# Six gathers first, the sum of first-layer weights on GpSimd, group 0 picked gather by gather, group 2 copied within SBUF

## The diff under test

Before, GpSimd issues 13 gathers in a row and eight more between additions; now it issues the six of groups 0 and 1, adds the two halves of `w0` in two pieces (the DVE did this before), then issues the five of group 2, and the other ten between additions. The rows of group 0 are spread and picked gather by gather, each with a semaphore of its own, and the tripled tile of group 0 is picked straight from the spread rows by a matrix that ScalarE widens. Group 2 is copied from `found` to `x0` within SBUF, one DMA for a gather, and its tripled and shifted tiles are made by TensorE, as those of group 1. The selection matrix is loaded ahead of both halves of `w0`, and `w1` is loaded in part after group 0's gathers and for the rest after group 1's. For the first three subs ScalarE scales four strips of ten in place of five. There are 4 slots of products in place of 3 and 20 warming matmuls in place of 21, and the places of the preparation are listed anew.

```diff
@@ -48,7 +48,10 @@
 AT_ONCE = [P // size for size in GROUP_B]
 GATHERS = [-(-FIELDS // at_once) for at_once in AT_ONCE]
+GATHERED_IN = [[1] * GATHERS[0], [GATHERS[1]], [1] * GATHERS[2]] + [[count - 1, 1] for count in GATHERS[3:]]
 PICKED = 2
+SELECTED = 3
 FIRST_GATHER = [sum(GATHERS[:g]) for g in range(GROUPS + 1)]
...
@@ -87,7 +90,7 @@
 PER_STRIP = 4
 STRIPS = -(-FIELDS // PER_STRIP)
 ALL_STRIPS = SUBS * STRIPS
-BY_ACT = ((0, 2, 4, 6, 8),) * (SUBS - 2) + ((0, 3, 5, 8), (0, 2, 4, 6))
+BY_ACT = ((0, 3, 5, 8),) * 3 + ((0, 2, 4, 6, 8),) * (SUBS - 5) + ((0, 3, 5, 8), (0, 2, 4, 6))
 BY_DVE = tuple(tuple(k for k in range(STRIPS) if k not in of_sub) for of_sub in BY_ACT)
 PRODUCTS = 6
 W1_PIECE = 8
@@ -95,8 +98,8 @@
 W1_BY_POOL = (W1_PIECES - 2, W1_PIECES - 1)
-HIGH_W1_AT = {3: 1, 6: 2, 11: 3, 14: 4}
-LOW_W1_AT = {9: 1, 15: 2}
+HIGH_W1_AT = {1: 0, 4: 1, 7: 2, 11: 3, 14: 4}
+LOW_W1_AT = {3: 0, 9: 1, 15: 2}
 HALF_B = OWN // 2
@@ -107,7 +110,7 @@
 Y_BANKS = 7
-WARM_UP = 21
+WARM_UP = 20
 WARM_PARTS = 1
 WARM_PRODUCTS = 1
 WARM_X1 = 1
@@ -116,36 +119,35 @@
-SPLIT_AT = (None, None, 10, 26, 46)
-PICK_AT = 2
-X0_LOW_AT = 3
-THRICE_AT = 4
-TILES_AT = (4, 6)
-PRODUCTS_AT = (5, 7)
-X0_T_AT = 8
-LAYER0_AT = 9
-GATHERS_AHEAD = FIRST_GATHER[3] + 2
-GATHERS_IN = {(0, 0): 1, (0, 1): 1, (0, 2): 1, (1, 0): 1, (1, 1): 1, (1, 2): 1, (2, 0): 1, (2, 2): 1}
+W0_FIRST = 4
+GATHERS_AHEAD = FIRST_GATHER[2]
+GATHERS_BEHIND = FIRST_GATHER[3]
+GATHERS_IN = {(0, 0): 2, (0, 1): 2, (1, 0): 1, (1, 1): 1, (2, 0): 1, (2, 1): 1, (3, 0): 1, (3, 1): 1}
 W1_BY_POOL_IN = {(1, 0): 0, (1, 1): 1}
 class Plan(NamedTuple):
+    split: int
+    thrice: int
+    tiles: tuple
+    products: tuple
     x0_t: int
-    products: list
-    layer0: list
+    kept: int
+    layer0: tuple
     x1: int
+SPREAD_AT = 1
 PLANS = {
-    (STRIPS, 4): Plan(3, [2, 3, 5, 7], [6, 7, 8, 9], 9),
-    (2 * STRIPS, 4): Plan(8, [8, 10, 12, 14], [11, 13, 15, 17], 18),
+    1: Plan(split=2, thrice=4, tiles=(4, 6), products=(5, 7), x0_t=8, kept=8, layer0=(9, 9), x1=9),
+    2: Plan(split=11, thrice=12, tiles=(13, 14, 15, 16), products=(14, 15, 16, 17), x0_t=12, kept=12,
+            layer0=(18, 18, 19, 19), x1=19),
+    3: Plan(split=28, tiles=(), thrice=None, x0_t=29, kept=30, products=(34, 35, 36, 37), layer0=(36, 37, 38, 39), x1=39),
+    4: Plan(split=48, tiles=(), thrice=None, x0_t=49, kept=50, products=(51, 52, 54, 55), layer0=(53, 54, 56, 57), x1=58),
 }
...
@@ -381,6 +378,10 @@
             return eng.tensor_tensor(x0_diag[:, u % DIAG_SLOTS, :, :], x0_t[:, u:u + 1, :].to_broadcast([P, SUB_B, FG]),
                                      mask[:].rearrange("p (b o) -> p b o", o=1).to_broadcast([P, SUB_B, FG]), ALU.mult)
+        def wait_gathered(eng, g):
+            for part, count in enumerate(GATHERED_IN[g]):
+                eng.wait_ge(gathered[g][part], 16 * count)
         def at_least(eng, s, value):
             if value > 0:
                 eng.wait_ge(s, value)
...
@@ -406,6 +407,14 @@
                                  found[0:rows_of, FIRST_GATHER[g] + begin:FIRST_GATHER[g] + end, :]
                                  ).then_inc(written[g], 16)
+            def move(g):
+                for k in range(GATHERS[g]):
+                    sp.wait_ge(gathered[g][k], 16)
+                    begin, end = AT_ONCE[g] * k, min(AT_ONCE[g] * k + AT_ONCE[g], FIELDS)
+                    sp.dma_start(x0[begin:end, columns_of(g)].rearrange("f (b d) -> f b d", d=D),
+                                 found[0:(end - begin) * GROUP_B[g], FIRST_GATHER[g] + k, :]).then_inc(x0_in[g], 16)
             def read(g):
                 sp.wait_ge(written[g], 48)
...
@@ -433,10 +442,14 @@
             sp.dma_start(mask[:], a["mask"]).then_inc(mask_in, 16)
             sp.dma_start(pick[:], a["pick"]).then_inc(pick_in, 16)
-            sp.wait_ge(gathered[0], 16 * GATHERS[0])
-            for i in range(W1_PIECES):
+            wait_gathered(sp, 0)
+            load_w1(0)
+            wait_gathered(sp, 1)
+            for i in range(1, W1_PIECES):
                 load_w1(i)
-            for g in range(PICKED, GROUPS):
+            for g in range(PICKED, SELECTED):
+                move(g)
+            for g in range(SELECTED, GROUPS):
                 write(g)
                 read(g)
             sp.dma_start(w2[:], a["L0_rec_f2"]).then_inc(w2_in, 16)
@@ -455,10 +468,11 @@
         def _(pool):
             def gather(n):
                 g = max(g for g in range(GROUPS) if FIRST_GATHER[g] <= n)
+                part = max(i for i in range(len(GATHERED_IN[g])) if sum(GATHERED_IN[g][:i]) <= n - FIRST_GATHER[g])
                 pool.indirect_dma_start(
                     out=found[:, n, :], out_offset=None, in_=a["tables"][:, :],
                     in_offset=bass.IndirectOffsetOnAxis(ap=rows[:, n:n + 1], axis=0),
-                ).then_inc(gathered[g], 16)
+                ).then_inc(gathered[g][part], 16)
             def low_w1(i):
                 of = w1_fields(i)
@@ -492,8 +506,13 @@
             pool.wait_ge(rows_ready, 1)
             for n in range(GATHERS_AHEAD):
                 gather(n)
+            pool.wait_ge(w0_in, 32)
+            for tiles in (slice(0, W0_FIRST), slice(W0_FIRST, T0)):
+                pool.tensor_tensor(w0[:, tiles, :], w0[:, tiles, :], w0_mirror[:, tiles, :], ALU.add).then_inc(w0_ready, 1)
+            for n in range(GATHERS_AHEAD, GATHERS_BEHIND):
+                gather(n)
             pool.wait_ge(mask_in, 16)
-            later = GATHERS_AHEAD
+            later = GATHERS_BEHIND
             for u in range(SUBS):
                 if u:
                     pool.wait_ge(x0_t_ready, group_of(u) + 1)
@@ -518,15 +537,17 @@
                 dve.tensor_tensor(w1_lo[:, of, :], w1_raw[:, of, :], w1_hi[:, of, :].bitcast(F32),
                                   ALU.subtract).then_inc(w1_lo_ready, 1)
-            def spread_found(g):
+            def spread_found(g, part):
+                begin, count = sum(GATHERED_IN[g][:part]), GATHERED_IN[g][part]
                 dve.wait_ge(mask_in, 16)
-                dve.wait_ge(gathered[g], 16 * GATHERS[g])
-                at_least(dve, x0_picked, g)
-                shape = [P, GATHERS[g], SUB_B, D]
-                dve.tensor_tensor(spread[:],
-                                  found[:, FIRST_GATHER[g]:FIRST_GATHER[g + 1], :].rearrange("p k (o d) -> p k o d", o=1).to_broadcast(shape),
+                dve.wait_ge(gathered[g][part], 16 * count)
+                at_least(dve, thrice_turned, g)
+                shape = [P, count, SUB_B, D]
+                dve.tensor_tensor(spread[:, begin:begin + count, :, :],
+                                  found[:, FIRST_GATHER[g] + begin:FIRST_GATHER[g] + begin + count, :]
+                                  .rearrange("p k (o d) -> p k o d", o=1).to_broadcast(shape),
                                   mask[:].rearrange("p (k b d) -> p k b d", k=1, d=1).to_broadcast(shape),
                                   ALU.mult).then_inc(spread_ready, 1)
...
@@ -604,39 +625,31 @@
             dve.memset(x0_parts[:].bitcast(F32), 1.0).then_inc(parts_set, 1)
-            dve.wait_ge(w0_in, 32)
-            dve.tensor_tensor(w0[:], w0[:], w0_mirror[:], ALU.add).then_inc(w0_ready, 1)
             dve.wait_ge(select_in, 16)
             dve.tensor_copy(select[:], select_raw[0:PART_ROWS, :]).then_inc(select_ready, 1)
-            spread_found(0)
+            for part in range(GATHERS[0]):
+                spread_found(0, part)
             low_x0(0)
             for i in range(TURNS[0]):
                 products0(0, i)
-            low_w1(0)
             sum_x1(0)
             dve.wait_ge(x0_t_ready, 1)
             diagonal(dve, 0).then_inc(first_diag_ready, 1)
             for q in range(ALL_STRIPS):
-                g, n, plan = prepared_at(q)
                 if q in LOW_W1_AT:
                     low_w1(LOW_W1_AT[q])
-                if q == 1:
-                    spread_found(1)
-                if q == X0_LOW_AT:
-                    low_x0(1)
-                if q in PRODUCTS_AT:
-                    products0(1, PRODUCTS_AT.index(q))
-                if q == STRIPS:
-                    sum_x1(1)
-                if q in SPLIT_AT:
-                    low_x0(SPLIT_AT.index(q))
-                if g is not None:
-                    if n in plan.products:
-                        products0(g, plan.products.index(n))
-                    if n == plan.x1:
-                        low_x1(g)
+                if q == SPREAD_AT:
+                    spread_found(1, 0)
+                for g, plan in PLANS.items():
+                    if q == plan.split + (g < PICKED):
+                        low_x0(g)
+                    if q in plan.products:
+                        products0(g, plan.products.index(q))
+                    if q == plan.x1:
+                        if g >= PICKED:
+                            low_x1(g)
                         sum_x1(g)
```

(114 more changed lines are left out.)

## What the kernel has to compute

```python
e = jnp.stack([tbl_0[ids[:, 0]], ..., tbl_38[ids[:, 38]]], axis=1)   # (512, 39, 16)
x0 = xk = e
outs = []
for W in (f0, f1, f2):            # (39*39, 128), (128*39, 128), (128*39, 128)
    b, f, d = x0.shape
    g = xk.shape[1]
    z = jnp.einsum('bfd,bgd->bfgd', x0, xk).reshape(b, f * g, d)
    cur = jnp.einsum('bpd,pm->bmd', z, W)
    outs.append(cur)
    xk = cur
z = jnp.sum(jnp.concatenate(outs, axis=1), axis=-1)
h = jnp.concatenate([z, dense_ctx], axis=1)
h = jnp.maximum(h @ W_top1 + b_top1, 0.0)
h = jnp.maximum(h @ W_top2 + b_top2, 0.0)
return h @ W_top3
```

## Baseline

| | before |
|---|---|
| time, median of 3 runs | 124.88 us (123.07 to 125.28) |
| profiled execution, its time | 123.32 us |
| span of its slowest core (core 7) | 121.5 us |
| spans of cores 0 to 7 | 112.2, 117.4, 116.0, 116.4, 116.2, 120.9, 119.6, 121.5 us |
| mean granted TensorE clock, cores 0 to 7 | 1.000, 0.941, 0.955, 0.955, 0.985, 0.958, 0.957, 0.930 |
| busy on core 7: PE, DVE, ACT, POOL | 107.0, 76.1, 58.0, 80.6 us |
| one addition on GpSimd, 128x512 | 1365 ns |
| products from SBUF tiles, 117x512 (+1 forms), mean | 1187 ns |
| products from PSUM tiles, 117x256 (+1 forms), mean | 392 ns |
| one gather on GpSimd, mean of 21 | 1015 ns |
| share of the chain that ended last: PE, DVE, DMA | 56%, 15%, 13% |

### Profiler output for the unedited kernel

The page is one execution under the profiler, slowest core; times in us unless marked ns, Lnnn a source line. Parts: engine busy times, 40 slices in busy tenths (PEclk is TensorE's granted clock), DMA queues, the critical chain, the costliest instruction groups (busy, mean ns, idle before and its releaser), DMA issues.

```text
span 121.5 us, 1888 instructions; the slowest of 8 cores (112.2 to 121.5 us)
## 1 busy us (share of the span) xinstructions
PE 107.0 (88%) x578; PEld 79.0 (65%) x578; DVE 76.1 (63%) x206; ACT 58.0 (48%) x192; POOL 80.6 (66%) x78
## 2 busy tenths in 40 slices
PE   3982954999999996897599999989999999999992
PEld 2761733645474463585388888677888888887991
DVE  3005211726878999959949775968957895991010
ACT  0500130136976960678135468964658667712021
POOL 1877771000489999999999999999757959930000
PEclk9999555569999999999959999999999999999999
DMA  0671799217200022700000023799893000000000
GB/s 7 144 221 8 247 262 343 30 47 204 78 3 8 8 21 74 252 6 3 3 0 11 3 21 60 236 302 309 274 337 111 3 0 0 0 0 5 0 0 0
DMA packets 10067, 11.05 MB, mean 91 GB/s; under 512 B 4754, under 2 KB 8655, under 8 KB 9930
## 3 DMA queue, kind: packets, MB, share of 16 engines
q1 hardware_dynamic: 8982, 9.76, 27.0%
q10 hardware_dynamic: 404, 1.02, 2.9%
q0 software_dynamic: 672, 0.17, 1.4%
HBM read 10.75 MB, written 0.19 MB: 90 GB/s over the span
## 4 chain that ended last, share of the span: by engine, by line
PE 56%; DVE 15%; DMA 13%; another core or an unknown queue 5%; issue 5%; SPq 3%; ACTq 1%; ACT 0%; DVEq 0%
PE strip L866 9%; PE strip L884 8%; PE strip L880 8%; PE strip L881 8%; DVE z L554 7%; PE acc L840 6%; DMA w_mirror<-in_w_lower 5%; DVE scaled L587 5%; PE acc L913 4%; DMA shifted<-x_fields 4%; PE strip L897 3%; DMA found<-in_tables,rows 2%; DMA x_fields<-found 1%; DMA ids_sb<-in_ids 1%
## 5 line engine op out<-in xcount | busy, mean ns | idle before, releaser
L474 POOL TENSOR_TENSOR added<-added,product 128x512 f32<-128x512 f32 x22 | 30.0, 1365 | 18.4 <-ACT product L711 17.4
L587 DVE SCALAR_TENSOR_TENSOR scaled<-strip,x_t,scaled 128x128 f32<-128x128 f32 x128 | 35.4, 343 | 7.2 <-PE strip L884 4.9
L711 ACT ACTIVATE product<-strip,x_t 128x128 f32<-128x128 f32 x88 | 25.2, 372 | 16.8 <-PE strip L884 11.3
L880 PE MATMUL strip<-w_hi,x_hi 128*128 128x512 f32 (+1 forms) x60 | 27.4, 456 | 0.0
L458 POOL DMA_INDIRECT found<-in_tables,rows x21 | 21.3, 1015 | 4.8 <-issue 3.7
L884 PE MATMUL strip<-w_hi,x_lo 128*128 128x512 f32 (+1 forms) x60 | 23.9, 399 | 0.0
L881 PE MATMUL strip<-w_lo,x_hi 128*128 128x512 f32 (+1 forms) x60 | 23.8, 396 | 0.0
L840 PE MATMUL acc<-z,w 117*128 117x256 f32 (+1 forms) x70 | 17.6, 381 | 5.0 <-issue 3.2
L840 PEld LDWEIGHTS acc<-z,w 117*128 117x128 f32 x70 | 13.1, 220 | 10.9 <-DVE z L554 4.8
L866 PE MATMUL strip<-w_raw,x_first 128*128 128x512 f32 (+1 forms) x40 | 20.1, 626 | 0.0
L554 DVE TENSOR_TENSOR z<-shifted,thrice 117x512 f32<-117x512 f32 (+1 forms) x12 | 14.2, 1187 | 1.0 <-issue 1.0
(11 more groups left out here) (80 smaller groups left out, 104.4 us busy)
## 6 DMA issues: line engine op xcount, KB each, us to landing
w<-in_L_rec_f SPq DMA_DIRECT2D x1, 2496.0 KB, 13.0
shifted<-x_fields SPq DMA_DIRECT2D x9, 273.0 KB
w_raw<-in_L_rec_f SPq DMA_DIRECT2D x4, 512.0 KB
wt<-in_W_top SPq DMA_DIRECT2D x1, 768.0 KB, 14.7
wt<-in_W_top SPq DMA_DIRECT2D x1, 512.0 KB, 15.4
w_raw<-in_L_rec_f SPq DMA_DIRECT2D x1, 448.0 KB
w<-in_w_upper ACTq DMA_DIRECT2D x1, 409.5 KB
w_mirror<-in_w_lower ACTq DMA_DIRECT2D x1, 409.5 KB
```

Source lines behind the costliest of these rows:

```text
L474: pool.tensor_tensor(added[:, u % 2, :, :], added[:, u % 2, :, :], product[:, product_number(u, k) % PRODUCTS, :, :], ALU.add).then_inc(ad ...
L587: dve.scalar_tensor_tensor(into, strip[:, slot_of_strip(q) % Y_BANKS, j, :], x0_t[:, u, f:f + 1], onto, ALU.mult, ALU.add).then_inc(scale_ ...
L711: last = act.activation(into[:, j, :], strip[:, slot_of_strip(q) % Y_BANKS, j, :], ACT.Copy, scale=x0_t[:, u, f:f + 1])
L880: pe.matmul(into, x1_hi[:, columns], hi, start=True, stop=False)
```

## Forecast, written ahead of the run

The prediction took the entry to group 0 as the first bound, where the DVE's weight sum delays the spread. Its terms, -1.5 - 0.5 - 1.7 + 0.7 = -3.0 us, led from 124.9 to 121.9 us, range 118.0 to 125.5 us.

## Measured

The changed kernel takes 139.02 us (138.95 to 140.96, median of 4 runs) against 124.78 us (123.07 to 125.28) for the kernel before in the same comparison: the ratio is 1.128, 95% interval 1.100 to 1.155. It is slower, by far more than the runs differ.

A forecast was written before the change was run, and what follows sets the result against it.

The forecast's parts named there:

- the term that stood at zero: Loop: cheaper products of group 2 from PSUM and three more strips of scaling on the DVE were taken to cancel.
- 1.5 us for the earlier spread: Entry: with the weight sum off the DVE, the spread of group 0's rows waits only for gathers; 1.5 us saved.
- 0.5 us for the tripled tile: Entry: forming group 0's tripled tile directly from the picks saves a step, 0.5 us.
- 1.7 us for the clock: Entry and first strips: shorter TensorE idle time before the picks should keep more of the granted clock; 1.7 us saved.
- that fits before the first product is ready: Entry: GpSimd's sum of the first-layer weights, some 2.4 us, was to finish before the first product is ready.
- The 1.2 us by which this term was sized: First strips: the loss at the low clock ascribed to four strips alone, taking 3.21 us against 1.98 us.
- the wait for an unseen queue: Start of the kernel: a wait of 3.07 us, assumed to stay as it was.
- Group 4's gathers: Loop: the last gather, behind two more rounds of additions, could come some 4 us later; 0.7 us lost on the path.
- seven banks of slack: Loop, group 4: the strips' slack of seven banks was the reason for counting only 0.7 us of the delay.
- The prediction's case for a slower kernel: Late gathers of groups 3 and 4 stall the DVE by 4 us, unseen queue as before: 127 us; slower, chance 0.14.

## Review

### Why the prediction was wrong

It forecast 121.9 us (118.0 to 125.5), faster; the kernel takes 139.0 us, against 124.8 us before. A strip is one of the 80 steps of layer 1.

**Main cause.** The change makes group 2's shifted tiles on TensorE, into one bank of PSUM that each product of the DVE must empty before the next tiles can be made, and places each of these products behind the scaling of a strip that TensorE has just made. The two engines then work in turns. With group 2 alone put back on its way through DRAM, the first 20 strips took 33.5 us in place of 40.9 us (27.0 us before the change), and the kernel 133.2 us. With nothing but those four products one strip earlier the same strips took 36.6 us and the kernel 136.8 us: the order alone costs 4.3 us of these 7.4 us. The rest holds the added matmuls and a wait of 2.65 us ahead of group 2's tripled tile, whose input ScalarE and the DVE split behind other work; how it is shared between them was not tried. Group 2 is about half of the 13.9 us that the first 20 strips lost.

**The step that failed** is the one that weighed group 2 by the DVE's busy time: "Group 2's products read PSUM instead of SBUF, which is cheaper for the DVE, but three more strips of scaling go to the DVE; I let these cancel." The first half is right: a product of 512 columns from PSUM takes 0.68 us, where those from SBUF tiles took 1.26 us on average before. But what mattered was who waits for whom, and the term that stood at zero measures 7.4 us for group 2's way and 2.1 us for the scaling. The wait of 2.95 us in front of a 0.5 us turn is not in anybody's busy time. Group 1 went through the same single bank in the kernel before, so the pattern was there to be read; the prediction didn't follow it.

**The scaling share** was in the same step. With ScalarE scaling five strips of ten again the first ten strips took 13.5 us in place of 17.7 us, but the next ten 2.3 us longer, and the kernel 137.2 us (1.086 times before). The new places of the second filter's high and low parts, which the prediction didn't mention, cost 2.2 us of the first ten strips: put back alone, they left the kernel at 138.2 us. The three single undoings add up to 7.4 + 2.1 + 2.2 = 11.7 us of the 13.9 us lost in the first 20 strips. They are not independent: the scaling and the filter's parts give back 4.2 and 2.2 us of the 4.7 us lost in the first ten strips. How the loss is shared beyond group 2 was not settled.

**The entry.** The prediction counted 1.5 us for the earlier spread, 0.5 us for the tripled tile and 1.7 us for the clock, 3.7 us in all. With the entry changed and the loop nearly as before, the kernel took 123.3 us against 124.9 us: 1.6 us, ratio 0.982 (0.966 to 0.998). The direction holds and the size is under half. What the entry gave and what the loop took from it are mixed in this: in one profiled execution each, the latest core began strip 0 at 23.6 us before, at 21.7 us in the changed kernel and at 20.3 us with the entry alone, where TensorE then stood for 5.0 us ahead of strip 29, waiting for GpSimd's additions. The median start of strip 0 moved less: 19.7, 19.7 and 18.8 us. GpSimd's sum takes 2.22 us, near the 2.4 us of the prediction, but "that fits before the first product is ready" left out that the DVE stands still meanwhile: a spread of 0.29 us took 2.85 us beside it. The idle time of TensorE grew from 2.70 us, before the first picks, to 4.14 us, before the last, on the slowest cores, in place of shrinking; by the median of the cores, the longest idle time before the picks grew from 1.7 to 2.4 us. So the premise of the 1.7 us for the clock failed. The clock itself rose on the slowest cores all the same, from 0.67 granted between 9 and 30 us (core 7 before) to 0.84 (core 0 in the changed kernel), and by the median of the cores from 0.84 to 0.87; what that was worth was not tried alone. The 1.2 us by which this term was sized belong to two strips and not to four: each of these strips' matmuls stands twice in the trace (40 entries for 20 strips). What did go is the wait for an unseen queue, which the prediction left as it was and which appears on no core after; why it went stays open.

**Group 4's gathers.** They were expected 4 us late, with 0.7 us of it on the path. Measured from strip 20, the last gather is issued 15.7 us after it before and 20.2 us after it now, so 4.5 us late is right. The price was not: strips 40 to 60 take 2.9 us more by the median of the cores and 6.9 us more on the slowest, where TensorE stood for 2.85 us and then ran part of the way at the lower level of its clock (granted 0.69 from 92 to 103 us). With GpSimd's last six gathers issued earlier the stretch gave back 1.4 us and the kernel's time did not fall (139.4 us). That the strips have seven banks of slack does not help where the DVE, which is to empty them, is the engine that stands: it stood for 3.10 us before group 4's first product.

The prediction's case for a slower kernel was a DVE stalled by late gathers, with the unseen queue as before, at 127 us. The stall was there and the queue was not, and the 13.9 us of the first 20 strips had no place in it.

### What to carry to other kernels

When a change replaces a transfer by matmuls into a bank that another engine must empty, write down for each turn what the emptying engine has in front of it in program order; the turn costs that queue, not the matmul. Busy time can fall, as it did here on three engines of four, while the span grows by 15.7 us. Place the instruction that frees a shared bank ahead of work that itself waits for the engine that needs the bank: four instructions moved one place gave back 4.3 us here. And an experiment that undoes one part can run into the next limit, as the changed entry did with GpSimd's additions; read its stretches, not its time alone.

### What the runs showed of the hardware

A DVE instruction with two SBUF inputs can be held for the whole of a GpSimd instruction, and for more than one. The spread of 128x128 took 0.29 us alone; it took 2.85 us on core 0, where it ended 0.17 us behind two sums of GpSimd that last 2.22 us together, and in the kernel with the changed entry alone it took 1.2 us or more on six cores, and 0.29 us on the two where it began 0.7 and 0.9 us ahead of the sum. The Trainium skill, in "SBUF — State Buffer", section "Who interferes with whom", says that a DVE instruction with two SBUF inputs contends with a GpSimd instruction that reads SBUF; its section "SBUF: two separate sides" adds that whichever starts first has the port pair for its whole instruction and the other is blocked. The traces agree that it blocks. They differ in one thing: on core 0 the spread is recorded from 11.01 us, 0.46 us ahead of the sum and during a gather, and was still held through both sums.

The products of the DVE fit the same reading, though no run isolates it: with both inputs in SBUF a product of 512 columns took 1.26 us on average before and 0.81 us after, when GpSimd was busy for less of the time, and from PSUM 0.68 us in both. One from SBUF took 0.68 us too, at 97.64 us in the changed kernel on core 0, when GpSimd was idle.
